# Routing of a mixture-of-experts layer: shorter rows in HBM, with residual and gate in a table of their own, and a reordered routing pipeline

**Trace summary.** The page is one execution under the profiler, slowest core; times in us unless marked ns, Lnnn a source line. Parts: engine busy times, 40 slices in busy tenths (PEclk is TensorE's granted clock), DMA queues, the critical chain, the costliest instruction groups (busy, mean ns, idle before and its releaser), DMA issues. The chain is left out here.

```text
span 3726.0 us, 58851 instructions
## 1 busy us (share of the span) xinstructions
PE 3274.4 (88%) x17188; PEld 1887.7 (51%) x17189; DVE 2353.3 (63%) x5733; ACT 1625.5 (44%) x2337; POOL 1280.3 (34%) x1530
## 2 busy tenths in 40 slices
PE   4999998898978999999699799999999755599997
PEld 3666665675643444443466223333333244588886
DVE  2556654676867878876366588889888388122222
ACT  0332331553534555556244256666666512123332
POOL 0344554345772333333356400000000044234343
PEclk7999999899988999999899789999999977799999
DMA  2000000002455333331355732222222175544442
GB/s 88 16 20 21 21 14 6 15 11 85 158 154 111 107 112 100 105 112 55 105 206 207 167 77 85 89 76 87 83 89 76 58 252 213 193 148 144 148 145 73
DMA packets 261639, 375.44 MB, mean 101 GB/s; under 512 B 36258, under 2 KB 214546, under 8 KB 261522
## 3 DMA queue, kind: packets, MB, share of 16 engines
q1 hardware_dynamic: 249202, 337.23, 28.7%
q0 software_dynamic: 8480, 33.70, 2.3%
q10 hardware_dynamic: 3840, 3.15, 0.7%
HBM read 242.87 MB, written 130.80 MB: 100 GB/s over the span
## 5 line engine op out<-in xcount | busy, mean ns | idle before, releaser
L1680 DVE TENSOR_REDUCE full_mx<-full_psS 128x1 f32<-128x512 f32 x1024 | 648.5, 685 | 63.2 <-PE full_psS L1538 62.4
L1636 ACT ACTIVATE full_pT<-full_psT 128x1024 f32<-128x1024 f32 x512 | 496.1, 1021 | 217.6 <-PE full_psT L1560 214.6
L1240 ACT ACTIVATE causal_pT<-causal_psT 128x1024 f32<-128x1024 f32 (+3 forms) x512 | 334.1, 705 | 229.4 <-PE causal_psT L1168 228.7
L1538 PE MATMUL full_psS<-full_ks,full_qs 96*128 96x512 bf16 x1024 | 361.7, 397 | 19.8 <-DMA full_ks<-parts_dram 19.5
L1348 POOL TENSOR_SCALAR_AFFINE_SELECT causal_pT<-causal_pT 128x256 f32<-128x256 f32 x512 | 204.9, 406 | 406.7 <-ACT causal_pT L1240 402.6
L1291 DVE TENSOR_REDUCE causal_mx<-causal_psS 128x1 f32<-128x384 f32 (+1 forms) x512 | 305.7, 619 | 38.0 <-PE causal_psS L1150 34.5
L1146 PE MATMUL causal_psS<-causal_ks,causal_qs 96*128 96x128 bf16 (+3 forms) x1024 | 282.0, 314 | 38.5 <-DMA causal_ks<-parts_dram 19.5
L1560 PE MATMUL full_psT<-full_qs,full_ks 98*128 98x512 bf16 x1024 | 303.6, 381 | 7.7 <-issue 5.3
L1721 POOL TENSOR_TENSOR full_vp<-full_vd,full_one 128x1024 f32<-128x1024 f32 x16 | 30.3, 1892 | 720.2 <-DMA full_vd<-v_dram 720.2
L1577 PE MATMUL full_psO<-full_pT,full_vp 128*32 128x512 f32 x2048 | 272.7, 604 | 0.2
L1538 PEld LDWEIGHTS full_psS<-full_ks,full_qs 96*128 96x128 bf16 x1024 | 94.3, 97 | 335.6 <-DVE full_mx L1680 235.6
(11 more groups left out here) (260 smaller groups left out, 5820.2 us busy)
## 6 DMA issues: line engine op xcount, KB each, us to landing
exp_w<-in_moe_W SPq DMA_DIRECT2D x35, 1024.0 KB, 7.2
exp_rt<-rows_dram SPq DMA_DIRECT2D x35, 772.0 KB, 4.3
parts_dram<-rot_parts SPq DMA_DIRECT2D x16, 1536.0 KB, 6.0
causal_qs<-parts_dram SPq DMA_DIRECT2D x384, 64.0 KB, 2.2
parts_dram<-mid_parts SPq DMA_DIRECT2D x16, 1536.0 KB, 6.0
full_qs<-parts_dram SPq DMA_DIRECT2D x384, 64.0 KB, 2.2
causal_ks<-parts_dram SPq DMA_DIRECT2D x360, 64.0 KB, 2.2
full_ks<-parts_dram SPq DMA_DIRECT2D x360, 64.0 KB, 2.2
```

The costliest lines, as they stand in the source:

```text
L1240: nc.scalar.activation(pT[:, u % 2, 2 * pr:2 * pr + 2, first_q(kt):T], psT[:, pr, :, first_q(kt):T], ACT.Exp, scale=HD ** -0.5).then_inc(e ...
L1538: last = nc.tensor.matmul(out, qs[p][0:KS, h, qt * P:(qt + 1) * P], ks[p][0:KS, h, 0:seen(qt)], start=True, stop=not causal)
L1636: nc.scalar.activation(pT[:, u % 2, 2 * pr:2 * pr + 2, first_q(kt):T], psT[:, pr, :, first_q(kt):T], ACT.Exp, scale=HD ** -0.5).then_inc(e ...
L1680: nc.vector.reduce_max(mx[:, qt, h:h + 1], psS[:, bank(b - 1, False, ("S", n)), 0:seen(qt)], axis=AX.X).then_inc(max_done, 1)
```

**Old kernel.**

| | us |
|---|---|
| time before, median of 3 runs (3731.07 to 3737.74) | 3732.36 |
| profiled execution, its own time | 3727.97 |
| span of the profiled execution | 3726.0 |
| busy in the span: PE / DVE / ACT / POOL | 3274.4 / 2353.3 / 1625.5 / 1280.3 |
| DMA, moved in the span | 375.44 MB |
| busy in 3400 to 3600 (experts): PE / POOL | 200.00 / 79.85 |
| busy in 2600 to 2650 (full attention): PE / POOL | 48.67 / 1.89 |
| busy in 3050 to 3100 (routing): PE / DVE / POOL | 28.26 / 40.08 / 22.15 |

**Reference program.**

```python
def _L1_ffn_ref(src, Wq, ..., ln2_g, ln2_b):
    ...
    attn = attn @ Wo + bo
    x = _layer_norm(src + attn, ln1_g, ln1_b)
    keys = (x @ router_w + router_b)[..., 0]
    expert_idx = jnp.remainder(jnp.floor(keys).astype(jnp.int32), N_EXPERTS)   # N_EXPERTS = 4
    ff_out = jnp.zeros_like(x)
    for e in range(N_EXPERTS):
        h = jax.nn.relu(x @ W1[e] + b1[e])                                    # 256 -> 1024
        y = h @ W2[e] + b2[e]                                                 # 1024 -> 256
        ff_out = ff_out + jnp.where((expert_idx == e)[..., None], y, 0.0)
    return _layer_norm(x + ff_out, ln2_g, ln2_b)
...
x = x + gb * _L1_ffn_ref(h, ...)      # gb: one gate row of 256 per sequence
return x
```

**Change tried.** Four things. (1) GpSimd, in the full attention phase, stores the residual and the gate of every sequence to a table `residual_dram`, two 256-word halves per token. (2) A row holds only normed token and number, 260 words. (3) The routing phase is reordered: the source is added by PE (a matmul with the identity into the same PSUM tile), two PSUM tiles and two attention tiles alternate, moments are read from PSUM, ACT applies mean and rstd with a shift that GpSimd computes, and DVE multiplies by the gain and adds the bias over the whole tile; moments run two steps ahead. (4) In the expert phase GpSimd loads residual and gate of the next tile's tokens from the table by two indirect DMAs.

```diff
@@ attention_phase, gpsimd
+            def store_residual(b):
+                rows = k.residual_dram[bass.ds(b * T, T)]
+                nc.gpsimd.dma_start(rows[:, 0:C].rearrange("(j p) c -> p j c", p=P), k.x[:, bass.ds(b * J, J), :]
+                                    ).then_inc(residual_stored, 16)
+                nc.gpsimd.dma_start(rows[:, C:2 * C], k.mrows_dram[3, b].partition_broadcast(T)
+                                    ).then_inc(residual_stored, 16)
...
                     expand_v(b + 1, i + p, 1 - p)
+                store_residual(b)
@@ rows
-ROW_X1, ROW_ID, ROW_X, ROW_GATE, ROW = 0, C, C + 4, 2 * C + 4, 3 * C + 4
+ROW_X1, ROW_ID, ROW = 0, C, C + 4
@@ route_phase
-        psA, psY = ps("psA", [P, CB, T]), ps("psY", [P, J, C])
+        psA, psY = ps("psA", [P, CB, T]), [ps(f"psY{i}", [P, J, C]) for i in range(2)]
@@ route_phase, tensor: project_out
-                to_channels(nc, k, psA, att).then_inc(aT_ps, 1)
+                to_channels(nc, k, psA, att[p]).then_inc(aT_ps, 1)
+                pe.wait_ge(src_loaded[p], 16 * (i + 1))
+                if not (isinstance(b, int) and b < 2):
+                    pe.wait_ge(z_done, b - 1)
+                first_of_bank = range(0, J, 2)
+                for j in first_of_bank:
+                    nc.tensor.matmul(psY[p][:, j, :], k.ident[:], src[p][:, j, :], start=True, stop=False)
                 pe.wait_ge(aT_done, b + 1)
-                pe.wait_ge(t_done, b)
                 for j in range(J):
+                    if j not in first_of_bank:
+                        nc.tensor.matmul(psY[p][:, j, :], k.ident[:], src[p][:, j, :], start=True, stop=False)
                     for cb in range(CB):
-                        last = nc.tensor.matmul(psY[:, j, :], aT[:, cb, j * P:(j + 1) * P], wo[:, cb, :],
-                                                start=(cb == 0), stop=(cb == CB - 1))
+                        last = nc.tensor.matmul(psY[p][:, j, :], aT[:, cb, j * P:(j + 1) * P], wo[:, cb, :],
+                                                start=False, stop=(cb == CB - 1))
@@ route_phase, scalar (fill_rows, the copies of gate and residual, is gone)
+            def normalize(b, p):
+                act.wait_ge(shift_done, b + 1)
+                if not (isinstance(b, int) and b < 2):
+                    act.wait_ge(member_done, b - 1)
+                for j in range(J):
+                    last = nc.scalar.activation(z[p][:, j, :], psY[p][:, j, :], ACT.Identity,
+                                                scale=ln1.rstd[:, j:j + 1], bias=shift[:, j:j + 1])
+                last.then_inc(z_done, 1)
@@ route_phase, gpsimd (before: rsqrt(b + 1), scatter(b); scatter no longer waits for copies)
+            def scale_and_shift(b):
+                ln1.rsqrt(nc, k, pool, b)
+                nc.gpsimd.tensor_tensor(minus_mean[:], ln1.mv[:, :, 0], minus_one[:], ALU.mult).then_inc(mean_done, 1)
+                pool.wait_ge(mean_done, b + 1)
+                pool.wait_ge(ln1.rstd_ready, b + 1)
+                nc.gpsimd.tensor_tensor(shift[:], minus_mean[:], ln1.rstd[:], ALU.mult).then_inc(shift_done, 1)
...
+                    if rest - p > 2:
+                        scale_and_shift(2 * i + p + 2)
+                    scatter(2 * i + p, p, p if rest > 2 else 2 + p)
@@ route_phase, vector (add_source and normalize are gone)
+            def moments(b, p):
                 dve.wait_ge(y_done, b + 1)
+                dve.wait_ge(z_done, b)
+                ln1.moments(nc, dve, lambda j: psY[p][:, j, :], b)
+
+            def scale(b, i, p):
+                dve.wait_ge(z_done, b + 1)
+                nc.vector.tensor_tensor(z[p][:], z[p][:], over_tiles(rowb["l1_ln1_g"][:]), ALU.mult).then_inc(z1g_done, 1)
...
+                dve.wait_ge(z1g_done, b + 1)
+                nc.vector.tensor_tensor(rows[p][:, :, ROW_X1:ROW_X1 + C], z[p][:], over_tiles(rowb["l1_ln1_b"][:]),
+                                        ALU.add).then_inc(x1_done, 1)
...
+                    if left > 2:
+                        moments(b + 2, p)
                     place_rows(b, i, p)
+                    if left > 1:
+                        scale(b + 1, i + p, 1 - p)
                         choose(b + 1, 1 - p)
@@ expert_phase, gpsimd
+            def fetch_residual(c, i, p):
+                pool.wait_ge(rt_loaded[p], 16 * (i + 1))
+                nc.gpsimd.tensor_tensor(fetch_pause[:, p:p + 1], k.eps[:, 0:1], k.eps[:, 0:1], ALU.add)
+                for s in range(2):
+                    nc.gpsimd.indirect_dma_start(res[p][:, s, :], None, k.residual_dram, bass.IndirectOffsetOnAxis(
+                        ap=rt[p][:, s, ROW_ID:ROW_ID + 1].bitcast(mybir.dt.uint32), axis=0),
+                        bounds_check=last_token, oob_is_err=False).then_inc(res_loaded[p], 16)
...
+                    c = RING * i + p
+                    if not (last and p == units(True) - 1):
+                        fetch_residual(c + 1, i + (p + 1) // RING, (p + 1) % RING)
+                    rsqrt(c, p)
+                    finish(c, i, p)
...
+            for p in range(RING):
+                last = nc.gpsimd.memset(res[p][:], 0.0)
```

More of the change, by code:

```diff
@@ L1421, in attention_phase @@
         att_stored = sem("att_stored")
+        residual_stored = sem("residual_stored")
         block = ctx.enter_context(nc.Block())
@@ L1744, in _ @@
             step(B - 1, half_B - 1, 1, last=True)
+            pool.wait_ge(residual_stored, 32 * B)
 def output_and_qkv_phase(nc, k, d):
@@ L2091, in route_phase @@
         ids = sb("ids", [P, B * J], I32)
-        gate = [sb(f"gate{i}", [P, C]) for i in range(2)]
         src = [sb(f"src{i}", [P, J, C]) for i in range(2)]
-        att = sb("att", [P, J, C])
+        att = [sb(f"att{i}", [P, J, C]) for i in range(2)]
         aT = sb("aT", [P, CB, T])
@@ L2098, in route_phase @@
         rows = [sb(f"rows_out{i}", [P, J, ROW]) for i in range(2)]
-        junk = sb("junk", [P, J, C])
         key, key_f, above = sb("key", [P, J]), sb("key_f", [P, J]), sb("above", [P, J])
@@ L2107, in route_phase @@
         slot_i = [sb(f"slot_i{i}", [P, J], I32) for i in range(2)]
-        pool_pause = sb("pool_pause", [P, 2])
+        pool_pause = sb("pool_pause", [P, 4])
         nxt = k.next_row
         ln1 = Norm(nc, ctx, "rou_ln1")
-        psA, psY = ps("psA", [P, CB, T]), ps("psY", [P, J, C])
+        minus_one, minus_mean, shift = sb("minus_one", [P, J]), sb("minus_mean", [P, J]), sb("shift", [P, J])
+        psA, psY = ps("psA", [P, CB, T]), [ps(f"psY{i}", [P, J, C]) for i in range(2)]
         psR = ps("psR", [P, T])
         PREFIX, TOTAL = psR[:, 0:J * NE], psR[:, J * NE:(J + 1) * NE]
-        weights, att_loaded, init = sem("weights"), sem("att_loaded"), sem("init")
-        gate_loaded = [sem(f"gate_loaded{i}") for i in range(2)]
+        weights, init = sem("weights"), sem("init")
+        att_loaded = [sem(f"att_loaded{i}") for i in range(2)]
         src_loaded = [sem(f"src_loaded{i}") for i in range(2)]
@@ L2118, in route_phase @@
         aT_ps, aT_done, y_done = sem("aT_ps"), sem("aT_done"), sem("y_done")
-        t_done, z1g_done, x1_done = sem("t_done"), sem("z1g_done"), sem("x1_done")
-        copied, member_done = sem("copied"), sem("member_done")
+        mean_done, shift_done = sem("mean_done"), sem("shift_done")
+        z_done, z1g_done, x1_done = sem("z_done"), sem("z1g_done"), sem("x1_done")
+        member_done = sem("member_done")
         key_step, slot_step = sem("key_step"), sem("slot_step")
@@ L2134, in _, with load_attention @@
                 sp.dma_start(ap[:], d[n]).then_inc(weights, 16)
[L2136 to L2140, removed]
+            def load_attention(b, p):
+                if not (isinstance(b, int) and b < 2):
+                    sp.wait_ge(aT_ps, b - 1)
+                sp.dma_start(att[p][:], k.att_dram[b]).then_inc(att_loaded[p], 16)
@@ L2142, in load_source, with round_ @@
             def load_source(b, p):
+                if not (isinstance(b, int) and b < 2):
+                    sp.wait_ge(y_done, b - 1)
                 sp.dma_start(src[p][:], k.src_dram[b]).then_inc(src_loaded[p], 16)
[L2145 to L2154, removed]
+            def round_(i):
+                for p in range(2):
+                    b = 2 * i + p
+                    load_attention(b + 4, p)
+                    load_source(b + 3, 1 - p)
@@ L2155, in _ @@
             for p in range(2):
+                load_attention(p, p)
                 load_source(p, p)
-                load_rows(p, p)
-            sp.wait_ge(aT_ps, 1)
-            load_attention(1)
+            load_attention(2, 0)
+            load_source(2, 0)
+            load_attention(3, 1)
             with sp.Fori(0, NE) as i:
-                for p in range(2):
-                    step(2 * i + p, p)
+                round_(i)
                 sp.dma_start(k.moe_w2[:, bass.ds(i, 1)].rearrange("p o k f -> p (o k) f"),
@@ L2165, in _, with project_out @@
```

(100 more changed lines are left out.)

**Outcome.** Run time went down by 1.3%.

The kernel after took 3685.2 us (median of 4 runs, 3680.93 to 3689.66) beside 3734.13 us for the kernel before (4 runs): a ratio of 0.987, 95% interval 0.9855 to 0.9886. That is 48.9 us by the medians and 42.5 us between the two profiled executions, with spans of 3683.5 us and 3726.0 us.

What follows compares the result with a forecast made beforehand. The prediction placed the change in routing, where no engine is full. Routing 41 us less, pads 7 less, attention and experts 2 more: 46 us less, 3686 us, range 3664 to 3712.

Steps and rivals of the forecast that it cites:

- 41 us from routing: Routing: 16 steps each 2.9 us shorter, minus 5 us more for filling the pipeline, 41 us less.
- ACT fills rows before it copies the attention, and so makes the projection late: Routing: filling waits 128.5 us in all for earlier scatters; a step takes 14.9 us with late projection, 11.3 without gaps.
- A step of 9.3 us, taken from the engines' loads: Routing after the change: DVE 8.6 to 9 us, POOL about 8, PE about 10; 9.3 us a step taken.
- PE about 10 us a step at the present clock, less at a higher one: Routing: PE's matmuls 7.9 us, about 10 with transposes and counts; less if a denser PE gets a higher clock.
- Pads 7 us less: Pads until the first row load: 13 us before, 6 expected with a third of the bytes, so 7 less.
- Attention and experts together 2 us more: Attention and experts are bound by PE; added DMA issues go to a POOL with room, 2 us allowed.
- The strongest way to a slower end: Stores and indirect loads delay attention's and experts' loads, PE waits 83 us, about 3770 us; chance of slower 0.04.

**Why the time came out as forecast, and which steps were not so.**

**The main cause.** Routing's step, from one sequence of 512 tokens to the next, fell from 11.95 to 9.16 us, 41.8 us over 15 steps; all stages that the change touches got 46.0 us shorter. Two things share it and help each other. The new order takes DVE's work from 10.5 to 8.2 us a step, 34 us of the 41.8: the sum with the source is made by PE, mean and rstd are applied by ACT, two operations over the whole tile replace eight. The other 8 us are waits of DVE that went. Short rows let scatters land in 2.8 us instead of 7.2 (the same new order with long rows), and in the new order that landing lies in the way of the next use of the row tile, the buffer that is scattered from. With short rows in the old order the kernel took 3716.3 us, with the new order and long rows 3717.0, with both 3685.2.

**41 us from routing.** The forecast of 3686 us, against 3685.2 measured, took 41 us from routing, 7 from the pads and gave 2 back. The stage of routing gave 41.4, but the agreement is partly luck. The forecast was 16 steps, each 2.9 us shorter (12.2 before, 9.3 after), less 5 us for a longer start of the pipeline. The 12.2 us came from 195 us for 16 steps, while the two starts that it names, 2972.72 and 3184.55, lie 211.8 us apart; what the other 17 us are it does not say. Measured, the step before was 11.95 us, so the loop gave 41.8 us and not the 46.4 of the sum, and the way to the first slot took 0.7 us longer and not 5. Two misses of more than 4 us cancel.

**ACT fills rows before it copies the attention, and so makes the projection late.** True, and small, as the forecast had it: it put an undisturbed step of the old order at 11.3 us. With the filling of rows taken out and the rows shortened, routing in the old order took 11.28 us a step, 10 us less over the loop, and DVE's 11.3 us of waiting for the projection were gone. The 128.5 us that ACT waited were mostly slack.

**A step of 9.3 us, taken from the engines' loads.** The forecast put DVE at 8.6 to 9 us a step, GpSimd at about 8 and PE at about 10 or less, and took 9.3 without saying which of them sets it. This step of the forecast failed, though its number came out close, and that is luck: no engine's load sets the step. DVE's work is 8.2 us; the other 0.9 us are waits, and they are not a matter of DVE's load: with the multiplication by the gain taken away, 1.22 us a step on DVE, the step stayed at 9.31 us. What sets it is a cycle over two steps: scatters out of a row tile, their landing, numbers and bias written to the same tile, choice of the expert, moments, scale and shift on GpSimd, the next scatters out of that tile. One turn in the trace takes 18.7 us. With four row tiles instead of two the step fell to 8.25 us and the kernel to 3674.5 us. The forecast listed the engines' loads and not the buffers that tie them.

**PE about 10 us a step at the present clock, less at a higher one.** Less, as it turned out: the clock granted to PE rose from 0.70 to 0.88 in the same 50 us of routing, while PE was busier there (40.16 us instead of 28.26), and PE was busy for about 7.2 us a step. It was not the limit: without the matmuls of the source the step was 9.11 us.

**Pads 7 us less.** 5.0 us less. From the first pad to the first row load it took 8.0 us instead of 13.1, where the forecast had 6 for a third of the bytes.

**Attention and experts together 2 us more.** Together they took 0.4 us more, out of two larger changes. Attention was 4.3 us longer in the kernel after. In three profiles without the table's stores it took 847.3 to 847.9 us, in five with them 847.4 to 854.7 (mean 851.8): about 4 us, with one of the five at nothing. The experts were 3.9 us shorter. They took 523.8 to 524.8 us in every kernel with the table and 528.4 to 529.6 without, so this is the table's; 2.4 us of it lie behind the last scatter to the output (9.0 us to the end before, 6.6 after), and why the end comes sooner there no run shows. The two nearly cancel.

**The strongest way to a slower end** was that 32 stores and 70 indirect loads hold up attention and experts by 83 us. Neither phase shows more than the 4.3 us above; the experts' weights landed in a median of 6.9 us, 7.2 before.

**What to carry to other kernels.**

When a reordering makes every engine lighter and none is full, look for the buffer with the fewest copies: follow one tile from its last reader to its next writer through every engine, landing of DMAs included, and divide that time by the number of copies. It is a bound beside the engines' loads; here it was about 9.2 us a step against 8.2 of DVE's work. Shortening what is scattered paid in two ways here, in landing time and in bytes that no longer hold up other loads, but its issue on GpSimd cost the same 1.03 us with rows of 260 words and of 772. To find whether an engine sets a step, take one of its operations away and see in which wait the time comes back.

**What the runs showed of the hardware that was not expected.**

Small GpSimd operations took longer beside one operation of DVE. In the kernel after, the timeline of the first sequence's shift, and then of one later step:

```profile
2982.91 0.20 POOL L2280 TENSOR_TENSOR rou_shift<-rou_minus_mean,rou_ln_rstd 128x4 f32<-128x4 f32 x1
...
3110.75 0.16 DVE L2316 COPY rou_rows_out<-rou_ids 128x4 int32 x1
3110.87 1.23 DVE L2319 TENSOR_TENSOR rou_rows_out<-rou_z,rou_rowb_l_ln_b 128x1024 f32<-128x1024 f32 x1
3110.97 1.18 POOL L2280 TENSOR_TENSOR rou_shift<-rou_minus_mean,rou_ln_rstd 128x4 f32<-128x4 f32 x1
...
3112.46 1.06 POOL L2272 DMA_INDIRECT rows_dram<-rou_rows_out,rou_slot_i  x1 [0.17 <-issue]
```

The shift is a product of 4 elements per partition. It took 0.20 us where DVE ran nothing beside it (at 2982.91) and 1.18 us here, ending at 3112.15, just as DVE's addition over two SBUF tiles ended at 3112.10. All eight shifts that started while this addition ran took 1.18 us; the eight others took 0.20 to 0.27. The Trainium skill, page "SBUF — State Buffer", section "Who interferes with whom", says that a DVE instruction with two SBUF inputs contends with a GpSimd instruction that reads SBUF. The trace agrees, with 1.18 us beside 0.20. The issue of a scatter was held too: six that started while this addition ran took 1.06 to 1.81 us, where most took 0.96, and each ended 0.82 to 0.84 us after it.

The landing of a scatter differed with the length of its rows and, for long rows, with the order of the routing: a median of 4.6 us with long rows in the old order (254 GB/s in that stretch), 7.2 with long rows in the new one (282 GB/s), 2.8 with short rows (174 GB/s), while its issue on GpSimd stayed at 1.03 us each in the kernels before and after.
